# A two-layer convolution kernel: conv taps taken row by row, evacuation ahead of the residual add, mixing further ahead, and stores moved to one queue

## Chip, cores and metric

One core of a Trainium2 chip. The metric is the device time of one launch, in microseconds (us); of several runs the median. Lower is better.

## What is computed

The input x is 16 images of 64 channels, 224 x 224, float32. Two layers follow each other, each with a residual:

```python
# layer 0: group norm (32 groups), then a 3x3 convolution with masked weights
x = x + conv3x3(_gn(x), weight * channel_mask * input_channel_mask) + bias * channel_mask
# layer 1: group norm; on 16 of the 64 channels a 1x31 and a 31x1 depthwise convolution,
# then a 1x1 convolution over all 64 channels and an exact gelu
y = _gn(x)
y1 = dw_31x1(dw_1x31(y[:, :16]))
out = x + gelu(w1 @ concat(y1, y[:, 16:]) + b1)
```

The statistics of a group norm span the whole image, so an image can't enter a layer before the layer before it has seen it all.

## The kernel before

**Tiles.** Each image is cut into an upper and a lower half of 112 rows, which lie in partitions 0 to 63 and 64 to 127 (one channel to a partition). A chunk is four rows of both halves, 128 x 896 values; an image is 28 chunks (`CH`).

**Stages.** The program is a chain of phases with a stage `between` them. In a phase, image n is in its last step (1x1 convolution, gelu, residual: "mix") while image m = n+1 is in its first (3x3 convolution) and image n+2 is read once for its statistics. The first phase (n = -1) has no mix, the phase for n = 14 reads no more statistics, the last (n = 15) has mix alone. So there are one phase without mix, 14 with all three, one with mix and conv, one with mix alone. `between` holds the depthwise convolutions of one image and 12 of the 28 chunks of statistics; in a phase with mix the other 16 follow, with chunks j = 0 to 15.

**What one round j of a phase does**, engine by engine (each runs its own list in order, and semaphores tie the lists together):

- TensorE (PE): `mix_chunk(n, j+1)` (4 matmuls in float32, L561), then `conv_chunk(m, j+2)` (27 taps x 4 quarter-array matmuls, L542). The product is exact enough in float16 by splitting: weights in two parts, the normalised image in `zh` and a rest `zl`, three products in all. `zh` and `zl` are rings of four chunks. The conv has two pairs of PSUM banks (`conv_bank`), used in turn, so conv j+2 waits until chunk j was evacuated (`evac_done`). Mix has one pair, so mix j+1 waits for the gelu of chunk j.
- ScalarE (ACT): `norm(m, j+3)` (L358 writes `zh`, L361 `z32`), which waits for `conv_done` of chunk j, because conv j still reads the last row of the ring slot that is overwritten; then `load_d` in rounds 0, 4, 8, 12 and 16 (L391: the depthwise result of four chunks into `x1`), `restore(n, j)` (L400: the layer input of the 16 special channels back from memory into `x1`; it waits for mix j), the gelu of chunk j (L427, L429), `store` of chunk j-1 for the upper half (L217), `save(m, j-1)` (L384), `load_x` (L223) and `load_stats` (L212) for the lower half each.
- VectorE (DVE): `rest(m, j+3)` (L770, `zl`), `chunk_stats` (L667), `add(j)` (L796: gelu + x + bias; it waits for the gelu and for the landing of the restore), `conv_out(j)` (L804, L807: evacuates conv j from PSUM into `x1`, over the rows that `add(j)` has just read), `x1_stats(j)` (L815).
- SyncE (SP) issues DMAs alone: `store` of the lower half, `load_x` and `load_stats` for the upper half.

`load_stats` of chunk k waits until chunk k-2 has been counted, since its two buffers `xs` are used in turn:

```python
def phase(n, mix, conv, stats):          # scalar engine, cut
    for j in range(CH):
        norm(m, j + 3)
        restore(n, j)                    # waits mix_done
        gelu                             # waits o_out: the store of the same buffer
        store(act, n, j - 1, 0)          # waits sum_done
        save(m, j - 1)                   # waits evac_done
        load_x(act, m, j + 6, (1,))
        load_stats(act, m + 1, j + ahead + 2, (1,))   # waits stat_used
```

The last image, with mix alone, uses four result buffers and four PSUM banks.

Of the kernel before, what the change touches and what calls it, by code (L numbers as in the profile page):

```python
# [16 lines left out]
def conv_preact_kernel(nc, x, w_co, w_ci, bias0, cmask, imask, k_v, k_h, b_h, b_v, w1t, b1,  # L17
# [7 lines left out]
    BL = 4  # L25
# [27 lines left out]
    with ExitStack() as ctx:  # L53
# [77 lines left out]
        conv_done, evac_done = sem("conv_done"), sem("evac_done")  # L131
# [82 lines left out]
        def store(eng, n, j, h):  # L214
            eng.wait_ge(sum_done, n * CH + j + 2)
            r = HH * h + BL * j
            eng.dma_start(out[n][:, r:r + BL, :], result(n, j)[halves[h]]).then_inc(o_out[j % 4], 16)  # L217

# [7 lines left out]
        def _(sp):  # L226
            def load_edge(m, h):
                sp.wait_ge(edge_z32[h], m)
                r = HH - h
                sp.dma_start(xe[halves[h], :], x[m][:, r, :]).then_inc(edge_in[h], 16)  # L230
# [38 lines left out]
            for k in range(SA0 + 2):  # L269
                load_stats(sp, 1, k, both)  # L270
# [12 lines left out]
            def phase(n, mix, conv, stats):  # L283
                m = n + 1
                ahead = SB if mix else SA0
                for j in range(CH):
                    if mix and j:
                        store(sp, n, j - 1, 1)
# [9 lines left out]
                    if stats and j + ahead + 2 < CH:  # L298
                        load_stats(sp, m + 1, j + ahead + 2, (0,))
# [4 lines left out]
                if mix:  # L304
                    store(sp, n, CH - 1, 1)

            def between(n, conv, stats):
# [15 lines left out]
                for c in range(SPLIT - 4):  # L323
                    sp.wait_ge(va_done, n * SPLIT + c + 1)
                    load_plane(c + 4)
                    if stats and c + 4 < SB + 2:
                        load_stats(sp, n + 2, c + 4, both)
# [23 lines left out]
        def _(act):  # L351
            def norm(m, c):
                big = m * CH + c
                act.wait_ge(x_in[c % XS], 32 * (XU * m + c // XS + 1))
                act.wait_ge(conv_done, big + 1)
# [47 lines left out]
            def phase(n, mix, conv, stats):  # L403
                m = n + 1

                for j in range(CH):
# [9 lines left out]
                    if mix:  # L416
                        if j % DG == 0 and j // DG + 2 < CH // DG:
                            load_d(j // DG + 2)
                        restore(n, j)
                        if stats and j < 2:  # L420
                            act.wait_ge(stat_used, (m + 1) * CH + SB + 3)
                        if last(n) and j >= 2:
                            act.wait_ge(o_out[j % 4], 1 + 32 * (OU * n + j // 4))
                        else:
                            act.wait_ge(o_out[(j + 2) % 4], 1 + 32 * (OU * n + (j - 2) // 4 + 1))
                        g, b = result(n, j), mix_bank(n, j)
                        nc.scalar.activation(flat(g[:, 0:2]), ps[:, b, 0:N], ACT.Gelu, bias=col(BU), scale=1.0)  # L427
                        for h in range(2):
                            ins = nc.scalar.activation(flat(g[halves[h], 2:4]), ps[halves[1 - h], b + 1, 0:N],  # L429
                                                       ACT.Gelu, bias=v[halves[h], BU:BU + 1], scale=1.0)  # L430
                        ins.then_inc(gelu_done, 1)
                        if j:
                            store(act, n, j - 1, 0)
# [7 lines left out]
                    if stats and j + ahead + 2 < CH:  # L441
                        load_stats(act, m + 1, j + ahead + 2, (1,))
                if mix:
                    store(act, n, CH - 1, 0)
# [39 lines left out]
        def _(pe):  # L484
            convs, mixes = pe.alloc_register("convs"), pe.alloc_register("mixes")
            pe.reg_mov(convs, EV0 - 1)
            pe.reg_mov(mixes, 1)
# [4 lines left out]
            def wait_turn(sem, at, count):  # L492

                pe.wait_ge(sem, at)
                pe.reg_add(count, count, 1)
# [28 lines left out]
            def conv_chunk(m, c):  # L524
                big = m * CH + c
                upto = big + (1 if c == CH - 1 else 2)
                at = turn(convs, NI * CH + EV0)
                pe.wait_ge(zh_done, upto)
# [414 lines left out]
```

## Time and profile before

| | us |
|---|---|
| median of 3 runs | 4738.5 (4736.9 to 4739.53) |
| the profiled execution | 4753.3 |
| its span, first to last instruction | 4751.4 |
| TensorE busy | 3589.9 (76%) |
| VectorE busy | 3185.6 (67%) |
| ScalarE busy | 2156.5 (45%) |
| DMA moved | 892.63 MB, mean 188 GB/s |
| mean granted TensorE clock | 0.887 of full |

Busy times are averages over unlike stages, so they name a candidate and not a bound. The waits say which engine stood still and who released it, and a timeline of a few chunks shows in what order. Times within the program are from the span's start.

### The profile page before, as it was taken

The numbers are of one execution on the slowest core, as the hardware profiler recorded it, in microseconds if no ns is written. First come the engines' busy times: TensorE is split into PE (matmuls) and PEld (weight loads), VectorE is DVE, ScalarE is ACT, GpSimd is POOL, SyncE is SP. The second block draws the span as 40 slices with busy tenths as digits, with TensorE's granted clock in tenths as the row PEclk, the third lists the DMA queues.
The fourth block names the chain that finished last, engine by engine and source line by source line (L and its number), as shares of the span: only waits on it lengthen the run. The fifth ranks groups of instructions, "written<-read, shape, count | busy, mean of one in ns | idle before, by whom it ended". The sixth has DMA issues, their size and how long they took to land.

```text
span 4751.4 us, 149686 instructions
## 1 busy us (share of the span) xinstructions
PE 3589.9 (76%) x60162; PEld 2566.6 (54%) x60162; DVE 3185.6 (67%) x4936; ACT 2156.5 (45%) x2845; POOL 30.5 (1%) x36
## 2 busy tenths in 40 slices
PE   2887878688786887868778786887868778687874
PEld 1564555555565565555655555564555655555561
DVE  6767767586675766758577675766757677575662
ACT  1334445444454444545444453544535444454544
POOL 0000000000000000000000000000000000000000
PEclk9998989899898998989889898988989889898985
DMA  8768687786877778687786877868687786876656
GB/s 210 183 154 202 168 209 189 185 209 166 212 181 190 204 181 207 172 205 199 192 205 165 214 188 186 210 169 209 177 201 199 191 204 162 206 195 149 153 141 171
DMA packets 414675, 892.63 MB, mean 188 GB/s; under 512 B 85316, under 2 KB 209348, under 8 KB 410308
## 3 DMA queue, kind: packets, MB, share of 16 engines
q10 hardware_dynamic: 214272, 458.97, 38.3%
q1 hardware_dynamic: 199620, 423.09, 35.9%
q8 instruction: 507, 8.31, 0.7%
q14 instruction: 276, 2.26, 0.2%
HBM read 569.77 MB, written 311.95 MB: 186 GB/s over the span
## 4 chain that ended last, share of the span: by engine, by line
issue 90%; PE 3%; DMA 3%; DVE 1%; ACTq 1%; ACT 1%; SPq 1%; POOL 0%; POOLq 0%; DVEq 0%
PE ps L542 2%; DMA x<-s_x_split 1%; ACTq L400 1%; DMA gt<-in_x 1%; PE ps L630 1%; PE ps L632 0%; DVE gt L796 0%; DVE x L807 0%; SPq L237 0%; DMA zt<-s_x_split 0%; DMA s_dw_out<-dwt 0%; PE ps L561 0%; ACT xs L429 0%; DMA x<-s_dw_out 0%; ACTq L391 0%
## 5 line engine op out<-in xcount | busy, mean ns | idle before, releaser
L542 PE MATMUL ps<-zh,wt 64*64 64x448 f16 (+1 forms) x34560 | 1828.2, 365 | 588.9 <-DVE x L807 533.8
L542 PEld LDWEIGHTS ps<-zh,wt 64*64 64x64 f16 x34560 | 1262.4, 115 | 1290.6 <-issue 998.0
L358 ACT ACTIVATE zh<-xt,v 128x896 f16<-128x896 f32 x448 | 509.1, 1136 | 1740.7 <-PE ps L542 1389.3
L542 PE MATMUL ps<-zl,wt 64*64 64x448 f16 (+1 forms) x17280 | 873.8, 336 | 0.0
L796 DVE SCALAR_TENSOR_TENSOR gt<-gt,v,x 128x896 f32<-128x896 f32 x434 | 496.6, 1145 | 497.5 <-DMA x<-s_x_split 435.9
L770 DVE TENSOR_TENSOR zl<-z,zh 128x896 f16<-128x896 f32 x448 | 486.3, 1086 | 458.5 <-ACT z L361 456.0
L542 PEld LDWEIGHTS ps<-zl,wt 64*64 64x64 f16 x17280 | 610.4, 106 | 176.2
L561 PE MATMUL ps<-x,w1n 64*64 64x448 f32 x3584 | 476.8, 596 | 294.1 <-DMA x<-s_dw_out 149.4
L807 DVE SCALAR_TENSOR_TENSOR x<-ps,v,xt 64x448 f32<-64x448 f32 x896 | 612.4, 683 | 13.4
L429 ACT ACTIVATE gt<-ps,v 64x448 f32<-64x448 f32 x868 | 546.3, 629 | 11.1
L815 DVE BATCH_NORM_STATS2 st<-x 128x6 f32<-128x448 f32 x896 | 516.5, 618 | 15.5
L361 ACT ACTIVATE z<-xt,v 128x896 f32<-128x896 f32 x448 | 501.3, 1119 | 0.0
L667 DVE BATCH_NORM_STATS2 st<-xs 128x6 f32<-128x448 f32 (+1 forms) x692 | 395.0, 615 | 59.9 <-DMA xs<-in_x 59.2
L889 DVE TENSOR_TENSOR dwt<-ps,dbias 112x448 f32<-112x448 f32 x256 | 159.2, 622 | 295.1 <-PE ps L632 155.6
L561 PEld LDWEIGHTS ps<-x,w1n 64*64 64x64 f32 x3584 | 147.5, 142 | 383.9 <-issue 353.2
L453 ACT ACTIVATE zt<-zt,bc 112x448 f32<-112x448 f32 x256 | 191.5, 759 | 298.9 <-DMA zt<-s_x_split 272.1
L804 DVE SCALAR_TENSOR_TENSOR x<-ps,v,xt 128x448 f32<-128x448 f32 x448 | 306.1, 683 | 15.0
L427 ACT ACTIVATE gt<-ps,v 128x448 f32<-128x448 f32 x434 | 269.8, 622 | 81.4 <-PE ps L561 40.6
L630 PE MATMUL ps<-toe,zt 112*112 112x127 f32 x1024 | 236.5, 317 | 91.5 <-ACT pa L459 50.9
L630 PE MATMUL ps<-toe,pa 112*112 112x127 f32 x1024 | 210.5, 288 | 42.0 <-DVE dwt L889 41.0
L630 PEld LDWEIGHTS ps<-toe,zt 112*112 112x112 f32 x1024 | 171.6, 206 | 112.2 <-ACT pa L459 71.1
L632 PE MATMUL ps<-toe,zt 112*112 112x127 f32 x1024 | 224.3, 305 | 0.0
(95 smaller groups left out, 1426.9 us busy)
## 6 DMA issues: line engine op xcount, KB each, us to landing
xs<-in_x SPq DMA_DIRECT2D x478, 224.0 KB, 4.4
xt<-in_x SPq DMA_DIRECT2D x454, 224.0 KB, 3.5
xt<-in_x ACTq DMA_DIRECT2D x442, 224.0 KB, 3.7
out_y<-gt ACTq DMA_DIRECT2D x434, 224.0 KB, 3.5
out_y<-gt SPq DMA_DIRECT2D x434, 224.0 KB, 3.3
s_x_split<-x ACTq DMA_DIRECT2D x896, 56.0 KB, 3.4
zt<-s_x_split SPq DMA_DIRECT2D x256, 196.0 KB, 6.2
s_dw_out<-dwt ACTq DMA_DIRECT2D x256, 196.0 KB, 3.4
```

The source lines that it names most:

```text
L358: nc.scalar.activation(zh[:, ring(c), 1:W + 1], xt[:, c % XS], ACT.Identity, bias=col(NB1), scale=col(R1)).then_inc(zh_done, 1)
L361: nc.scalar.activation(z32[:, c % 2], xt[:, c % XS], ACT.Identity, bias=col(NB1), scale=col(R1)).then_inc(z32_done, 1)
L429: ins = nc.scalar.activation(flat(g[halves[h], 2:4]), ps[halves[1 - h], b + 1, 0:N], ACT.Gelu, bias=v[halves[h], BU:BU + 1], scale=1.0)
L542: ins = nc.tensor.matmul(ps[tile_of(h, g), conv_bank(c) + g, e * W:(e + rows) * W], wt[halves[h], hl, 3 * ky + kx, :], zz[halves[h], row:r ...
L561: ins = nc.tensor.matmul(ps[tile_of(h, g), mix_bank(n, j) + g, 0:N], w1n[halves[h], :], x1[halves[h], r:r + 2, :], start=True, stop=True)
L630: nc.tensor.matmul(o[:, m * H:m * H + BAND], planes[0][:, m * HH:(m + 1) * HH], band[:, PAD:TW], start=(m == 0), stop=False, skip_group_ch ...
L667: ins = dve_.bn_stats(st1[:, bass.ds(2 * k + r, 1), :].rearrange("p a s -> p (a s)"), chunk[:, 2 * r:2 * r + 2, :])
L770: dve_.tensor_tensor(zl[:, ring(c), 1:W + 1], z32[:, c % 2], zh[:, ring(c), 1:W + 1], ALU.subtract).then_inc(zl_done, 1)
L796: dve_.scalar_tensor_tensor(result(n, j), result(n, j), col(B0), x1[:, BL * j:BL * j + BL, :], ALU.add, ALU.add).then_inc(sum_done, 1)
L804: dve_.scalar_tensor_tensor(flat(x1[:, r:r + 2, :]), ps[:, b, 0:N], col(SOUT), flat(xt[:, j % XS, 0:2, :]), ALU.mult, ALU.add)
L807: ins = dve_.scalar_tensor_tensor(flat(x1[half, r + 2:r + 4, :]), ps[halves[1 - h], b + 1, 0:N], v[half, SOUT:SOUT + 1], flat(xt[half, j % ...
L815: ins = dve_.bn_stats(st2[:, 2 * j + r, :], x1[:, BL * j + 2 * r:BL * j + 2 * r + 2, :])
```

## The change

Five edits.

1. **Taps by row.** `conv_chunk` runs the nine products of one tap row together (all of `zh`, `zh`, `zl`), and the row that reads the ring slot above comes first (second in every fourth chunk). A new semaphore `conv_top` is raised after that row; `norm` and `rest` wait for it in place of `conv_done`. The conv now starts with its own chunk in the ring and waits for the next chunk only ahead of its last tap row.
2. **Evacuation first.** VectorE's round is `conv_out(j)`, `x1_stats(j)`, `rest(j+3)`, `add(j+1)`, `chunk_stats`, with `add(0)` ahead of the loop.
3. **Mix further ahead.** TensorE runs mix 0, 1, 2 ahead of the loop and then conv j+2, mix j+3. ScalarE runs restore and gelu of chunk 0 ahead of the loop, and of chunk j+1 at the end of round j, behind save, `load_x`, `load_stats` and `load_d`.
4. **Stores.** Both halves of a result are stored from SyncE's queue, none from ScalarE's.
5. **Statistics** are loaded one chunk less far ahead (`ahead + 1` for `ahead + 2`).

```diff
@@ sync
+            def store(n, j):
+                sp.wait_ge(sum_done, n * CH + j + 2)
+                for h, half in enumerate(halves):
+                    r = HH * h + BL * j
+                    sp.dma_start(out[n][:, r:r + BL, :], result(n, j)[half]).then_inc(o_out[j % 4], 16)
@@ scalar, norm
-                act.wait_ge(conv_done, big + 1)
+                act.wait_ge(conv_top, big + 1)
@@ scalar, phase
+                if mix:
+                    gelu(0)
                 for j in range(CH):
...
-                        if j:
-                            store(act, n, j - 1, 0)
                     if conv and j:
                         save(m, j - 1)
...
-                    if stats and j + ahead + 2 < CH:
-                        load_stats(act, m + 1, j + ahead + 2, (1,))
+                    if stats and j + ahead + 1 < CH:
+                        load_stats(act, m + 1, j + ahead + 1, (1,))
+                    if mix:
+                        if j % DG == 0 and j // DG + 2 < CH // DG:
+                            load_d(j // DG + 2)
+                        if j + 1 < CH:
+                            gelu(j + 1)
@@ tensor, conv_chunk
-                pe.wait_ge(zh_done, upto)
+                pe.wait_ge(zh_done, big + 1)
+                pe.wait_ge(zl_done, big + 1 + ZL0)
...
+                rows = (1, 0, 2) if c % 4 == 0 else (0, 1, 2)
+                for q, ky in enumerate(rows):
+                    if q == 2 and c < CH - 1:
+                        at = turn(tails, NI * CH + ZL0 + 2)
+                        pe.wait_ge(zh_done, big + 2)
+                        wait_turn(zl_done, at, tails, 2 if c == CH - 2 else 1)
...
+                    if ky == 0:
+                        ins.then_inc(conv_top, 1)
@@ tensor, phase
                 if mix:
-                    mix_chunk(n, 0)
+                    for j in range(3):
+                        mix_chunk(n, j)
                 for j in range(CH):
-                    if mix and j + 1 < CH:
-                        mix_chunk(n, j + 1)
                     if conv and j + 2 < CH:
                         conv_chunk(m, j + 2)
+                    if mix and j + 3 < CH:
+                        mix_chunk(n, j + 3)
@@ vector, rest
-                dve.wait_ge(conv_done, big + 1)
+                dve.wait_ge(conv_top, big + 1)
@@ vector, phase
+                if mix:
+                    add(0)
                 for j in range(CH):
                     if conv:
+                        conv_out(j)
+                        x1_stats(j)
                         if j + 3 < CH:
                             rest(m, j + 3)
...
+                    if mix and j + 1 < CH:
+                        add(j + 1)
                     if stats and j + ahead < CH:
                         chunk_stats(m + 1, j + ahead)
-                    if mix:
-                        add(j)
-                    if conv:
-                        conv_out(j)
-                        x1_stats(j)
```

**ScalarE, one round of a phase with all three images.** `s_x_split` is the memory that keeps the 16 channels, `in_x` the input, `out_y` the output. Before:

```order
L358 ACTIVATE zh<-xt,v 128x4x224 [waits conv_done,x_in6]
L361 ACTIVATE z<-xt,v 128x896 [waits zl_done]
L395 REGISTER_ALU
L400 DMA x<-s_x_split 16x896 [waits mix_done]
L400 DMA x<-s_x_split 16x896
L427 ACTIVATE gt<-ps,v 128x448 [waits o_out1]
L429 ACTIVATE gt<-ps,v 64x448 x2
L217 ISA [waits sum_done]
L217 DMA out_y<-gt 64x896
L381 REGISTER_ALU
L384 DMA s_x_split<-x 16x896 [waits evac_done]
L384 DMA s_x_split<-x 16x896
```

And now (line numbers of the changed kernel):

```order
L357 ACTIVATE zh<-xt,v 128x4x224 [waits conv_top,x_in5]
L360 ACTIVATE z<-xt,v 128x896 [waits zl_done]
L383 DMA s_x_split<-x 16x896 [waits evac_done]
L383 DMA s_x_split<-x 16x896
L218 ISA [waits evac_done]
L218 DMA xt<-in_x 64x896
L209 REGISTER_ALU
L212 ISA [waits stat_used]
L212 DMA xs<-in_x 64x896
L394 REGISTER_ALU
L399 DMA x<-s_x_split 16x896 [waits sum_done,mix_done]
L399 DMA x<-s_x_split 16x896
```

The restore stood right behind the norm, and save, `xt` and `xs` behind the gelu; now all of these stand ahead of the restore, and the wait for `stat_used` is the last one ahead of it.

**VectorE, one round of the same phase.** Before:

```order
L770 TENSOR_TENSOR zl<-z,zh 128x4x224 [waits z32_done,zh_done,conv_done]
L667 BN_STATS st<-xs 128x6 [waits s_in1]
L667 BN_STATS st<-xs 128x6
L796 SCALAR_TENSOR_TENSOR gt<-gt,v,x 128x896 [waits r_in3,gelu_done]
L804 SCALAR_TENSOR_TENSOR x<-ps,v,xt 128x448 [waits conv_done,sum_done]
L807 SCALAR_TENSOR_TENSOR x<-ps,v,xt 64x448 x2
```

And now:

```order
L818 SCALAR_TENSOR_TENSOR x<-ps,v,xt 128x448 [waits conv_done]
L821 SCALAR_TENSOR_TENSOR x<-ps,v,xt 64x448 x2
L827 REGISTER_ALU
L829 BN_STATS st<-x 128x6 [waits evac_done]
L829 BN_STATS st<-x 128x6
L784 TENSOR_TENSOR zl<-z,zh 128x4x224 [waits z32_done,zh_done,conv_top]
L808 REGISTER_ALU
L810 SCALAR_TENSOR_TENSOR gt<-gt,v,x 128x896 [waits r_in1,gelu_done]
```

The evacuation had the add of its own round ahead of it, and has now the add of the round before.

**TensorE, the start of a phase and its first conv, now** (`w1n` are the weights of the 1x1 convolution):

```order
L497 REGISTER_ALU [waits gelu_done,d_in0]
L574 MATMUL ps<-x,w1n 64x448 x4
L533 REGISTER_ALU [waits zh_done]
L497 REGISTER_ALU [waits evac_done,zl_done]
L552 MATMUL ps<-zh,wt 64x448 x24
L552 MATMUL ps<-zl,wt 64x448 x12
L552 MATMUL ps<-zh,wt 64x448 x24
L552 MATMUL ps<-zl,wt 64x448 x12
L497 REGISTER_ALU [waits zl_done,zh_done]
L552 MATMUL ps<-zh,wt 64x448 x24
L552 MATMUL ps<-zl,wt 64x448 x12
```

Before, the same conv was one run of 72 `zh` and 36 `zl` matmuls behind all its waits; the matmuls are as many, and the wait for the next chunk now stands ahead of the last third.

## Rows read from the trace of the kernel before

**Rows 1.** Page, part 1: busy time, share of the span, instructions.

```profile
PE 3589.9 (76%) x60162; PEld 2566.6 (54%) x60162; DVE 3185.6 (67%) x4936; ACT 2156.5 (45%) x2845; POOL 30.5 (1%) x36
```

**Rows 2.** Waits, whole span: engine and line <- releaser: us in total, times, longest.

```profile
ACT zh L358 <- PE ps L542: 1389.3, 364, 10.1
PE ps L542 <- DVE x L807: 533.8, 296, 7.4
...
DVE gt L796 <- DMA x<-s_x_split: 435.9, 140, 15.3
```

**Rows 3.** Timeline, VectorE, chunks 8 and 9: start, us, operation [idle before <- releaser].

```profile
1005.70 1.15 DVE L667 BATCH_NORM_STATS2 st<-xs 128x6 f32<-128x448 f32 x2
1010.44 1.15 DVE L796 SCALAR_TENSOR_TENSOR gt<-gt,v,x 128x896 f32<-128x896 f32 x1 [3.60 <-DMA x<-s_x_split]
1011.63 0.68 DVE L804 SCALAR_TENSOR_TENSOR x<-ps,v,xt 128x448 f32<-128x448 f32 x1
1012.33 1.38 DVE L807 SCALAR_TENSOR_TENSOR x<-ps,v,xt 64x448 f32<-64x448 f32 x2
...
1015.80 1.15 DVE L667 BATCH_NORM_STATS2 st<-xs 128x6 f32<-128x448 f32 x2
1016.87 1.14 DVE L796 SCALAR_TENSOR_TENSOR gt<-gt,v,x 128x896 f32<-128x896 f32 x1
```

**Rows 4.** Timeline, TensorE, the same stretch.

```profile
1003.35 3.61 PE L542 MATMUL ps<-zh,wt 64*64 64x448 f16 x72 [0.32 <-DVE x L807]
...
1008.48 0.95 PE L561 MATMUL ps<-x,w1n 64*64 64x448 f32 x8
1013.95 5.18 PE L542 MATMUL ps<-zh,wt 64*64 64x448 f16 x72 [4.52 <-DVE x L807]
...
1020.66 0.93 PE L561 MATMUL ps<-x,w1n 64*64 64x448 f32 x8
1021.41 3.61 PE L542 MATMUL ps<-zh,wt 64*64 64x448 f16 x84
```

**Rows 5.** Timeline, ScalarE and its queue (ACTq), the same stretch.

```profile
1002.40 1.14 ACT L358 ACTIVATE zh<-xt,v 128x896 f16<-128x896 f32 x1 [3.44 <-PE ps L542]
1002.45 0.79 ACTq L391 DMA_DIRECT2D x<-s_dw_out  x2
...
1003.79 0.69 ACTq L400 DMA_DIRECT2D x<-s_x_split  x1
```

**Rows 6.** Windows: stretch, us; busy of each engine (x); granted clock, DMA share, GB/s.

```profile
30.00:62.00 32.00, 0.69 (x2) 0.50 (x2) 23.44 (x48) 0.00 (x0) 0.00 (x0) 1.00 1.03 237
...
947.00:1075.00 128.00, 105.12 (x2000) 70.03 (x2000) 101.29 (x144) 63.19 (x81) 0.00 (x0) 0.91 0.80 206
1075.00:1131.00 56.00, 49.64 (x992) 35.22 (x996) 45.44 (x64) 29.90 (x39) 1.45 (x1) 0.97 0.65 168
4113.00:4296.00 183.00, 153.10 (x2980) 103.58 (x2984) 147.37 (x208) 93.62 (x120) 1.46 (x1) 0.93 0.76 195
170.00:231.00 61.00, 53.20 (x1160) 39.52 (x1156) 53.52 (x84) 21.60 (x20) 0.00 (x0) 1.00 0.63 172
```

**Rows 7.** One line's instructions, L400 (the restore), whole span: issue to landing.

```profile
DMA to landing us min/median/max: 1.9/2.8/7.6
```

**Rows 8.** Page, part 6: DMA issues, KB each, median us to landing.

```profile
xs<-in_x ACTq DMA_DIRECT2D x214, 224.0 KB, 4.8
```

**Rows 9.** Timeline, TensorE, start of the phase around 937 us.

```profile
943.42 1.77 PE L561 MATMUL ps<-x,w1n 64*64 64x448 f32 x8 [4.49 <-ACT gt L429]
```

**Rows 10.** Timeline, VectorE, last image: two adds twelve chunks apart.

```profile
4667.60 2.21 DVE L796 SCALAR_TENSOR_TENSOR gt<-gt,v,x 128x896 f32<-128x896 f32 x2 [6.22 <-DMA x<-s_x_split]
...
4714.05 2.22 DVE L796 SCALAR_TENSOR_TENSOR gt<-gt,v,x 128x896 f32<-128x896 f32 x2 [6.88 <-DMA x<-s_x_split]
```

**Rows 11.** Page, part 5: the gelu's two groups, busy, mean ns.

```profile
L429 ACT ACTIVATE gt<-ps,v 64x448 f32<-64x448 f32 x868 | 546.3, 629 | 11.1
...
L427 ACT ACTIVATE gt<-ps,v 128x448 f32<-128x448 f32 x434 | 269.8, 622 | 81.4 <-PE ps L561 40.6
```

More of the change, by code:

```diff
@@ L268, in _ @@
             load_edge(0, 0)
-            for k in range(SA0 + 2):
+            for k in range(SA0 + 1):
                 load_stats(sp, 1, k, both)
@@ L286, in phase @@
                 for j in range(CH):
-                    if mix and j:
-                        store(sp, n, j - 1, 1)
+                    if mix:
+                        store(n, j)
                     if conv:
@@ L297, in phase @@
                                 load_edge(m + 1, 0)
-                    if stats and j + ahead + 2 < CH:
-                        load_stats(sp, m + 1, j + ahead + 2, (0,))
+                    if stats and j + ahead + 1 < CH:
+                        load_stats(sp, m + 1, j + ahead + 1, (0,))
                     if not mix and j == 1:
@@ L325, in between @@
                     load_plane(c + 4)
-                    if stats and c + 4 < SB + 2:
+                    if stats and c + 4 < SB + 1:
                         load_stats(sp, n + 2, c + 4, both)
@@ L404, in phase, with gelu @@
                 m = n + 1
+                def gelu(j):
+                    restore(n, j)
+                    if stats and j < 2:
+                        act.wait_ge(stat_used, (m + 1) * CH + SB + 3)
+                    if last(n) and j >= 2:
+                        act.wait_ge(o_out[j % 4], 1 + 32 * (OU * n + j // 4))
+                    else:
+                        act.wait_ge(o_out[(j + 2) % 4], 1 + 32 * (OU * n + (j - 2) // 4 + 1))
+                    g, b = result(n, j), mix_bank(n, j)
+                    nc.scalar.activation(flat(g[:, 0:2]), ps[:, b, 0:N], ACT.Gelu, bias=col(BU), scale=1.0)
+                    for h in range(2):
+                        ins = nc.scalar.activation(flat(g[halves[h], 2:4]), ps[halves[1 - h], b + 1, 0:N],
+                                                   ACT.Gelu, bias=v[halves[h], BU:BU + 1], scale=1.0)
+                    ins.then_inc(gelu_done, 1)
+                if mix:
+                    gelu(0)
                 for j in range(CH):
@@ L415, in phase @@
                             norm_edge(m, 0)
[L416 to L431, printed above, removed]
-                        if j:
-                            store(act, n, j - 1, 0)
                     if conv and j:
@@ L440, in phase @@
                     ahead = SB if mix else SA0
-                    if stats and j + ahead + 2 < CH:
-                        load_stats(act, m + 1, j + ahead + 2, (1,))
-                if mix:
-                    store(act, n, CH - 1, 0)
+                    if stats and j + ahead + 1 < CH:
+                        load_stats(act, m + 1, j + ahead + 1, (1,))
[4 more added lines that the diff above has]
+                            gelu(j + 1)
                 if conv:
@@ L484, in _ @@
         def _(pe):
[L485 removed]
+            convs, tails, mixes = (pe.alloc_register(name) for name in ("convs", "tails", "mixes"))
             pe.reg_mov(convs, EV0 - 1)
+            pe.reg_mov(tails, ZL0 + 2)
             pe.reg_mov(mixes, 1)
```

42 lines of the change are left out of this document (18 added, 24 removed).

## The prediction

> **What bounds the kernel now.** I read the page's busy times first. TensorE is busy 76% and VectorE 67% [rows 1], so neither is full, and the chain of waits on the page is 90% "issue" and names no bound. The sums of the waits do [rows 2]: ScalarE waits 1389 us for the conv before it may normalise the next chunk, TensorE waits 534 us for the evacuation, and VectorE waits 436 us for the restored channels ahead of its add. The timeline shows that these are one loop. Chunk 8 of an image: conv 8 ends, and at 1002.40 ScalarE may start its norm; only behind it are the two restores of chunk 8 issued, the second at 1003.79 [rows 5]. It lands 6.6 us later, since at 1010.44 the add starts that waited 3.60 us for it; the evacuation of conv 8 stands behind that add in VectorE's list, at 1011.63 to 1013.71 [rows 3]; and conv 10 starts at 1013.95, having waited 4.52 us, at the lower clock: its first 72 matmuls take 5.18 us instead of 3.61 [rows 4]. So from the end of a conv to the start of the conv after next there are norm, restore, landing, add and evacuation, while TensorE has only one conv and one mix to do in that time.
>
> What the engines would need: TensorE 5.13 us for a conv (1003.35 to 1008.48) and 0.75 for a mix (1020.66 to 1021.41), 5.88 a chunk [rows 4]. VectorE 6.43 with statistics (1010.44 to 1016.87), of which 1.07 are the statistics, so 5.36 without [rows 3]. I cut windows at the evacuations of chunks 0, 16 and 24: 128 us for 16 chunks (8.0 each, with statistics), 56 for the next eight (7.0); in the image that has no statistics beside it chunks 0 to 24 take 183 us (7.6) [rows 6]. That image has less work for VectorE and no less time for its first chunks, so the loop bounds it, not the work. The DMA engines are 0.80 busy at 206 GB/s in the first stretch [rows 6], and 16 rounds of 1.72 MB (the input twice 0.459, out 0.459, 0.344 of small ones) in 128 us are about that.
>
> **The change, part by part.**
>
> *Taps by row, finer waits.* No matmul is added. The norm may start two thirds of a conv earlier (one third in every fourth chunk), so its 2.3 us and the rest behind it leave the path. The wait in the middle of the conv is for a chunk that is then ready some 5 us ahead; ScalarE's norm, VectorE's rest and TensorE's last third would have to be late by that to show. The extra wait may leave a gap in the pipe: rows show conv following mix with none [rows 4], so I take 0; 0.1 us at 28 chunks of 16 images, 45 us, is its upper bound, where TensorE is the bound.
>
> *Evacuation first.* The evacuation of conv j (2.08 us, rows 3) starts as soon as that conv ends. Conv j+2 needs it only after mix, conv, mix, 6.6 us later: 4.5 us of slack where there was none. Late next is `add(j+1)`, 4.17 us into the round (1011.63 to 1015.80, [rows 3]), and behind it the statistics, 2.26 us together.
>
> *Restore and gelu at the end of ScalarE's round.* Without statistics, the restore of chunk j+1 waits for mix j+1, 0.8 us after conv j ends, is issued by 1.6 and lands with the median of 2.8 [rows 7] near 4.2, just when the add wants it; VectorE has 0.5 us a chunk to spare and TensorE 4.5, so TensorE bounds: 5.95 us a chunk, with 0.07 for joints. With statistics it is another matter. The restore stands behind `load_stats`, which waits for the statistics at the end of VectorE's previous round. That closes a **new loop within VectorE's round**: call its start S. At S+0.2 `xs` is issued (0.5), then two restores (0.8), the second at S+1.1; it lands; add and statistics take 2.26, and the next round starts. No row shows a restore right behind an `xs`, so I bound it. At best it lands in 2.8, at S+3.9, and nothing waits: 6.43 a chunk. At worst: behind the 448 KB of `load_d` it took 6.6 [rows 3, 5], 3.8 more than the median, so behind 224 KB half of that, 4.7: S+5.8, 8.1 a chunk. I take S+5.3, 7.6 a chunk, nearer the worse end, since `xs` itself, issued at S+0.2, lands 4.8 later [rows 8] and the restore shares its queue. The Trainium skill (DMA: Bandwidth & Descriptors, Queues, rings and completion order) says that on each DMA engine descriptors are consumed in ring order; that speaks against this edit, and the trace agrees in the 6.6 us. The same page (Anatomy of one DMA) puts a transfer at 2.0 us plus bytes over 436 GB/s, an estimate of only 0.5 us for the `xs` ahead; by that the sum would be the fast rival's below.
>
> *`load_d` moved behind `load_stats`.* In rounds 4, 8, 12 (and 0) two more issues (0.79, [rows 5]) and 448 KB stand ahead of the restore: second restore at S+1.9, landing 6.6 later plus 0.4 for the `xs`, S+8.9, so 11.2 us for such a round (10.8 to 11.9).
>
> *Stores.* ScalarE loses one issue and the wait for the add; SyncE gains one, 0.5 us, with two or three others in 6 us. Bytes are the same. One queue alone moved 237 GB/s at the start of the program [rows 6], so I cost this at nothing in the common phases. In the last image it counts: there four chunks take 15.5 us (46.45 for 12, [rows 10]), with ScalarE's list waiting for each add before it issues the store. Without that: gelu 0.62 + 2 x 0.63 = 1.9 [rows 11] plus about 1.0 for issues, 2.9 a chunk, 11.6 for four; seven times 3.9 is 27, I take **-25**.
>
> *Statistics loaded one chunk later.* Still issued 11 us ahead of use, against 4.8 to land [rows 8]; nothing.
>
> **The sum**, against the profiled 4753.3 us. For each of 14 images:
> - chunks 0 to 16: round 0 is 10 (restore 1 stands behind `load_d`), 3 x 11.2, 11 x 7.6, round 15 has no `load_stats`, 6.4: 133.6 for 128, **+5.6**.
> - chunks 16 to 24: 8 x 5.95 = 47.6 for 56, **-8.4**. The long restore of round 16 costs VectorE 4 us, and TensorE's slack covers it.
> - start: mix 1 waits 4.49 us for gelu 0 as before [rows 9], but the first restore no longer has a third `load_d` ahead, so evacuation 0 starts 2.7 earlier: **-2.7**. End: the norm of the next image still waits for its statistics, but evacuation stands ahead of that wait: **-3**.
>
> Together -8.5, times 14: **-119**. The image without statistics: 10 + 23 x 6.0 = 148 for 183, and -5 at its ends: **-40**. The first phase, ten chunks in 61 us [rows 6], 6.1 each, falls to VectorE's 5.36 over some twelve undisturbed chunks: **-9**. Last image -25. Sum -193: 4560 profiled. The profiled run stands 14.8 over the median, so **4545 us**.
>
> **Rivals.**
> - *Fast:* the restore is not held up, 6.43 a chunk with statistics and 10.8 with `load_d`. Chunks 0 to 16 take 119.5, -8.5; per image -22.6, times 14 is -316, with -74 for the rest -390: 4348. For it: median landing 2.8, ScalarE's queue carries less. Against: `xs` right ahead.
> - *Nearly given back:* landing at the upper bounds, 8.1 and 11.9, 141.2 us, +13.2; per image -0.9. With -74, and 20 lost to gaps within the conv: 4668 in the median.
> - *Slower:* the new loop through `load_stats` and restore costs more than the old one. Place: ScalarE's queue in rounds 1 to 14. Against 128 us the other terms give 14.1 us an image and 5.3 more from the rest, so it decides once a common round passes 8.7 us, landing at S+6.4. At 9.0, with 13 for `load_d`, the stretch is 154.4, +26.4, per image +12.3, times 14 +172, less 74: +98, 4837. For it: SyncE's stores (448 KB) are issued just ahead of S, and longest landings are 7.6 [rows 7]. Against: less is in ScalarE's queue than before.
> - *Nothing happens:* DMA bandwidth bounds already. Against: 237 GB/s and more were moved, 206 are [rows 6].
>
> **How the numbers follow.** Forecast 0.55, fast 0.22, nearly given back 0.10, slower 0.10, nothing 0.03. The range reaches three quarters of the way to the fast rival's end (4348) and just past the nearly-given-back one (4668): 4400 to 4700. About 0.2%, 10 us, is what a measurement can tell: faster 0.87, same 0.03, slower 0.10.
>
> **What would show it.** TensorE's wait for the evacuation falls from 534 us to a third, ScalarE's norm waits for far less; VectorE's wait ahead of the add stays large, moved to rounds 1 to 14 of each phase, with some 4 to 5 us every fourth chunk. Chunks 0 to 16 near 134 us, 16 to 24 near 48, the image without statistics near 148. The forecast is wrong if chunks without statistics don't come down to 6, or if the restore behind `xs` lands in under 3 us or over 5.

## The result and the profile after

The changed kernel takes 4853.5 us (median of 4 runs, 4850.1 to 4861.1), the kernel before 4738.2 (4 runs, 4736.9 to 4739.5): the ratio is 1.025 (95% interval 1.023 to 1.026). It is slower, where faster was forecast with a chance of 0.87. The time lies 153 us above the range, and within 17 us of the "slower" rival's 4837.

The page's busy times, of after (as [rows 1]):

```profile
PE 3650.7 (75%) x60162; PEld 2654.7 (55%) x60162; DVE 3142.7 (65%) x4937; ACT 2184.3 (45%) x2845; POOL 17.7 (0%) x36
```

The matmuls are as many, and VectorE is busy for less. The waits of after (engine and line <- releaser: us in total, times, longest), beside [rows 2]:

```profile
ACT gt L414 <- issue: 1285.6, 262, 8.7
...
DVE gt L810 <- DMA x<-s_x_split: 868.8, 261, 14.1
...
PE ps L574 <- ACT gt L416: 697.1, 266, 6.5
...
ACT zh L357 <- PE ps L552: 80.0, 47, 8.1
...
PE ps L552 <- DVE x L821: 29.0, 18, 8.9
```

The two waits that the change aimed at are gone: the norm's wait for the conv fell from 1389 to 80 us, and the conv's wait for the evacuation from 534 to 29. The wait of the add for the restored channels has doubled (436 to 869), and another has grown from 122 us: TensorE's mix waits for the gelu (L574, 697 us). Mix has one pair of PSUM banks that only the gelu empties, and the gelu now stands at the end of ScalarE's round, behind the restore. The first row is ScalarE's side of it: 1286 us ahead of the gelu in which its own list of waits and issues holds it ("issue" names no engine).

Windows of after, cut at the evacuations of chunks 0, 16 and 24 of the image at 954 us (columns as in [rows 6]):

```profile
954.50:1111.00 156.50, 114.61 (x1980) 76.02 (x1980) 101.12 (x145) 66.39 (x83) 0.00 (x0) 0.85 0.72 174
1111.00:1157.60 46.60, 45.34 (x951) 32.60 (x946) 44.15 (x65) 32.41 (x40) 0.55 (x1) 1.00 0.77 203
```

Chunks 16 to 24, without statistics, got faster (46.6 for 56 us). Chunks 0 to 16, with them, take 156.5 for 128, at a granted clock of 0.85 for 0.91. The DMA engines moved less there, 174 GB/s at a share of 0.72 for 206 at 0.80: bandwidth is not what ran out.

The starts of all evacuations, read from the timeline of each kernel, give the same picture over the whole program. Means over the 14 images with statistics, in us, then the rest:

| stretch | before | after | difference | predicted |
|---|---|---|---|---|
| chunks 0 to 16 | 127.3 | 156.3 | +29.0 | +5.6 |
| chunks 16 to 24 | 55.2 | 46.4 | -8.8 | -8.4 |
| chunks 24 to 27, and 27 to the next image's first | 105.4 | 98.4 | -7.0 | -5.7 |
| sum of one image | | | +13.2 | -8.5 |
| 14 images | | | +185 | -119 |
| image without statistics and its ends | | | -48 | -40 |
| first phase, chunks 0 to 27 | 191.5 | 178.4 | -13 | -9 |
| last image, first add to the end | 99.1 | 79.9 | -19 | -25 |

The rest is -2 ahead of the first evacuation; together +103, which is what the spans differ by (4854.2 and 4751.4).

One round of the slow stretch, timeline of after, VectorE, ScalarE and the queues, rows of other work left out (start, us, operation [idle before <- releaser]):

```profile
1010.38 1.15 DVE L810 SCALAR_TENSOR_TENSOR gt<-gt,v,x 128x896 f32<-128x896 f32 x1 [2.80 <-DMA x<-s_x_split]
...
1011.45 1.15 DVE L681 BATCH_NORM_STATS2 st<-xs 128x6 f32<-128x448 f32 x2
...
1011.70 1.22 SPq L226 DMA_DIRECT2D out_y<-gt  x2
...
1012.51 0.67 DVE L818 SCALAR_TENSOR_TENSOR x<-ps,v,xt 128x448 f32<-128x448 f32 x1
...
1012.76 0.48 ACTq L212 DMA_DIRECT2D xs<-in_x  x1
...
1013.16 0.52 SPq L218 DMA_DIRECT2D xt<-in_x  x1
...
1013.39 1.25 ACTq L399 DMA_DIRECT2D x<-s_x_split  x2
...
1013.92 0.52 SPq L212 DMA_DIRECT2D xs<-in_x  x1
...
1019.78 1.15 DVE L810 SCALAR_TENSOR_TENSOR gt<-gt,v,x 128x896 f32<-128x896 f32 x1 [3.02 <-DMA x<-s_x_split]
...
1020.85 1.15 DVE L681 BATCH_NORM_STATS2 st<-xs 128x6 f32<-128x448 f32 x2
...
1021.91 0.67 DVE L818 SCALAR_TENSOR_TENSOR x<-ps,v,xt 128x448 f32<-128x448 f32 x1
```

This is the prediction's loop, with S = 1012.51. The statistics end at S, the `xs` is issued at S+0.25 and the two restores right behind it. Their landing, in the rows of L399 in 1012 to 1016 us, and over the whole span (for the 1.9/2.8/7.6 of [rows 7]):

```profile
DMA to landing us min/median/max: 4.8/5.1/5.5
...
DMA to landing us min/median/max: 1.9/4.6/8.8
```

The second restore, issued near S+1.7, takes 5.5 to land, the add starts at S+7.27, and add and statistics take 2.13: the next round starts at S+9.40. The round is typical: over the 154 common rounds of the 14 images (1 to 3, 5 to 7, 9 to 11, 13 and 14) the second restore is issued at S+1.7 and takes 5.4 to land, in the median. In a round with `load_d` 448 KB more stand ahead:

```profile
1031.27 0.67 DVE L818 SCALAR_TENSOR_TENSOR x<-ps,v,xt 128x448 f32<-128x448 f32 x1
...
1042.53 1.15 DVE L810 SCALAR_TENSOR_TENSOR gt<-gt,v,x 128x896 f32<-128x896 f32 x1 [7.02 <-DMA x<-s_x_split]
...
1044.66 0.67 DVE L818 SCALAR_TENSOR_TENSOR x<-ps,v,xt 128x448 f32<-128x448 f32 x1
```

That round is 13.4 us; over the 42 such rounds the second restore takes 8.5 to land in the median. In this image the eleven common rounds average 9.3 and the three with `load_d` 13.2.

### The profile page after: what moved, and what is told of

Its sections match the earlier page's. It is cut to its first block, busy times and chain, and to the rows that moved or that the text cites. A ratio compares the mean times of both kernels' runs of the same rounds, so it can differ in the third digit from the quotient of the medians.

```text
span 4854.2 us, 150897 instructions
## 1 busy us (share of the span) xinstructions
PE 3650.7 (75%) x60162; PEld 2654.7 (55%) x60162; DVE 3142.7 (65%) x4937; ACT 2184.3 (45%) x2845; POOL 17.7 (0%) x36
## 3 DMA queue, kind: packets, MB, share of 16 engines
q1 hardware_dynamic: 234260, 522.44, 43.5%
q14 instruction: 276, 2.26, 0.2%
## 4 chain that ended last, share of the span: by engine, by line
issue 90%; DMA 3%; PE 3%; ACTq 1%; DVE 1%; SPq 1%; ACT 1%; POOL 0%; POOLq 0%; DVEq 0%
DMA x<-s_x_split 2%; PE ps L552 1%; DMA gt<-in_x 1%; ACTq L399 1%; PE ps L644 1%; PE ps L646 0%; PE ps L574 0%; DVE st L681 0%; SPq L238 0%; DMA s_dw_out<-dwt 0%; DMA x<-s_dw_out 0%; ACT gt L416 0%; POOL v L336 0%; ACTq L390 0%; DMA zt<-s_x_split 0%
## 5 line engine op out<-in xcount | busy, mean ns | idle before, releaser
L552 PE MATMUL ps<-zh,wt 64*64 64x448 f16 (+1 forms) x34560 | 1994.8, 360 | 84.8 <-issue 48.0
L552 PEld LDWEIGHTS ps<-zh,wt 64*64 64x64 f16 x34560 | 1337.0, 114 | 662.7 <-issue 371.8
L574 PE MATMUL ps<-x,w1n 64*64 64x448 f32 x3584 | 560.5, 696 | 853.7 <-ACT gt L416 697.1
L552 PE MATMUL ps<-zl,wt 64*64 64x448 f16 (+1 forms) x17280 | 1122.1, 349 | 1.7 <-issue 1.7
L552 PEld LDWEIGHTS ps<-zl,wt 64*64 64x64 f16 x17280 | 680.4, 111 | 188.2 <-issue 27.5
L574 PEld LDWEIGHTS ps<-x,w1n 64*64 64x64 f32 x3584 | 136.4, 153 | 1023.8 <-issue 1006.6
L821 DVE SCALAR_TENSOR_TENSOR x<-ps,v,xt 64x448 f32<-64x448 f32 x896 | 611.7, 683 | 13.2
L416 ACT ACTIVATE gt<-ps,v 64x448 f32<-64x448 f32 x868 | 545.7, 629 | 10.8
L818 DVE SCALAR_TENSOR_TENSOR x<-ps,v,xt 128x448 f32<-128x448 f32 x448 | 301.2, 672 | 10.8 <-PE ps L560 2.4
```

The source lines that it names most:

```text
L552: ins = nc.tensor.matmul(ps[tile_of(h, g), conv_bank(c) + g, e * W:(e + nr) * W], wt[halves[h], hl, 3 * ky + kx, :], zz[halves[h], row:row ...
L574: ins = nc.tensor.matmul(ps[tile_of(h, g), mix_bank(n, j) + g, 0:N], w1n[halves[h], :], x1[halves[h], r:r + 2, :], start=True, stop=True)
L818: dve_.scalar_tensor_tensor(flat(x1[:, r:r + 2, :]), ps[:, b, 0:N], col(SOUT), flat(xt[:, j % XS, 0:2, :]), ALU.mult, ALU.add)
L821: ins = dve_.scalar_tensor_tensor(flat(x1[half, r + 2:r + 4, :]), ps[halves[1 - h], b + 1, 0:N], v[half, SOUT:SOUT + 1], flat(xt[half, j % ...
```

## The experiments

Times are medians in us; the ratio is to the kernel before on the same chip. Kernels e1 to e4 ran together (before 4741.3), e5 to e8 (4753.6), and e9 to e12 (4745.6). "Chunks 0 to 16" is the mean over the 14 images with statistics in the profiled execution.

| kernel | time | ratio (95%) | chunks 0 to 16 |
|---|---|---|---|
| e1 after, ScalarE's statistics loads behind the gelu | 4172.7 | 0.883 (0.880 to 0.886) | 107.7 |
| e2 after, ScalarE waits but SyncE issues the load | 4387.0 | 0.928 (0.925 to 0.930) | 122.0 |
| e3 after, `load_d` ahead of the statistics' load | 4623.1 | 0.976 (0.974 to 0.978) | 139.7 |
| e4 before, with taps by row alone | 4748.0 | 1.002 (1.000 to 1.003) | 127.2 |
| e5 after, upper store on ScalarE, head of round | 5873.0 | 1.234 (1.232 to 1.237) | 182.9 |
| e6 e1 with the old taps and waits | 4446.5 | 0.935 (0.934 to 0.937) | 115.5 |
| e7 e1 with VectorE's old order | 5002.8 | 1.054 (1.050 to 1.057) | 157.6 |
| e8 e1, upper store on ScalarE, head of round | 5777.2 | 1.214 (1.212 to 1.217) | 175.7 |
| e9 e1, `load_d` behind the gelu too | 4153.6 | 0.876 (0.874 to 0.879) | 106.1 |
| e10 e1, restore and gelu right behind the norm | 4209.6 | 0.887 (0.885 to 0.890) | 110.8 |
| e11 e1, SyncE loads all statistics | 4198.0 | 0.885 (0.883 to 0.887) | 108.8 |
| e12 e1, upper store on ScalarE, behind the gelu | 4192.1 | 0.884 (0.882 to 0.886) | 107.4 |

### Opening the loop: e1, e2, e3

e1 moves three lines, and nothing else:

```diff
-                    ahead = SB if mix else SA0
-                    if stats and j + ahead + 1 < CH:
-                        load_stats(act, m + 1, j + ahead + 1, (1,))
                     if mix:
                         if j % DG == 0 and j // DG + 2 < CH // DG:
                             load_d(j // DG + 2)
                         if j + 1 < CH:
                             gelu(j + 1)
+                    ahead = SB if mix else SA0
+                    if stats and j + ahead + 1 < CH:
+                        load_stats(act, m + 1, j + ahead + 1, (1,))
```

> The changed kernel with ScalarE's load_stats moved behind the restore and gelu of the same round; nothing else. Theory A (the loss is a loop within VectorE's round, closed by the wait for stat_used ahead of the restore in ScalarE's list): restores are issued before the round starts, chunks 0 to 16 fall from 156 us to 116-122, 4290 to 4370 us. Theory B (contention: both halves of a store and all loads fall together whatever the order): chunks 0 to 16 stay over 145, above 4750 us.

It took 4172.7, 681 us less than after and 12% less than before. The expectation of the loop (theory A) held against that of contention (theory B), and the gain is larger than it gave. Waits and windows of e1, chunks 0 to 16 and 16 to 24:

```profile
ACT gt L414 <- issue: 396.7, 191, 4.7
...
PE ps L574 <- ACT gt L416: 223.0, 108, 4.6
```

```profile
857.50:965.80 108.30, 99.46 (x1984) 69.71 (x1984) 100.35 (x146) 66.52 (x83) 0.00 (x0) 0.95 0.94 253
965.80:1012.30 46.50, 45.22 (x948) 32.57 (x944) 44.05 (x65) 32.43 (x40) 0.55 (x1) 1.00 0.75 202
```

The same bytes go at 253 GB/s, and VectorE is busy 100.35 of 108.3 us, TensorE 99.46. In a common round VectorE waits for nothing, so its work is the bound there. A round of e1:

```profile
903.42 1.05 ACTq L399 DMA_DIRECT2D x<-s_x_split  x2
...
903.90 1.15 DVE L810 SCALAR_TENSOR_TENSOR gt<-gt,v,x 128x896 f32<-128x896 f32 x1
...
906.02 0.67 DVE L818 SCALAR_TENSOR_TENSOR x<-ps,v,xt 128x448 f32<-128x448 f32 x1
906.27 0.48 ACTq L212 DMA_DIRECT2D xs<-in_x  x1
...
910.19 1.14 DVE L810 SCALAR_TENSOR_TENSOR gt<-gt,v,x 128x896 f32<-128x896 f32 x1
...
912.31 0.67 DVE L818 SCALAR_TENSOR_TENSOR x<-ps,v,xt 128x448 f32<-128x448 f32 x1
```

The restore issued at 903.42 is the one that the add at 910.19 uses, 6.8 us later, and no add waits: the round is 6.29.

e2 keeps the wait in its old place and takes the issue and its 224 KB away from ScalarE's queue (SyncE loads both halves):

```diff
@@ sync, phase
-                        load_stats(sp, m + 1, j + ahead + 1, (0,))
+                        load_stats(sp, m + 1, j + ahead + 1, both)
@@ scalar, phase
                     if stats and j + ahead + 1 < CH:
-                        load_stats(act, m + 1, j + ahead + 1, (1,))
+                        k = j + ahead + 1
+                        act.wait_ge(stat_used, (m + 1) * CH + k - (4 if k < early(m + 1) + 2 else 2) + 4)
```

> ScalarE keeps its wait for the statistics at the same place, but SyncE issues both halves of the load. It tells the wait (theory A1) from the 224 KB ahead in ScalarE's own queue (theory A2). A1: the restore still starts at the round's start and lands near 5 us after it, a common round falls only from 9.3 to 7.5-8.5 us, 4550 to 4750 us. A2: the queue was most of it, rounds under 7 us, under 4500 us.

4387.0 is under the 4500 of A2, and the common rounds average 6.7, under its 7: the queue was most of it. The wait alone still costs something, since e1 is faster. Of the 681 us between after and e1, the issue and the bytes ahead of the restore are 466 (4853 to 4387; by the ratios 9.7 points) and the wait is 214 (4.5 points); in the rows, chunks 0 to 16 go from 156.3 to 122.0 and then to 107.7. With the wait alone most rounds are 6.3 to 7.7, and those with `load_d` 10 to 13.

The restores of e2 say what the `xs` ahead of them did. The second restore of the 154 common rounds is issued at S+0.6 for S+1.7 in after, and takes 3.7 us to land for 5.4 (medians): 1.1 us are the earlier issue and 1.7 us the landing, although SyncE issues the same 224 KB in the same round. Over the whole span (1.9/4.6/8.8 in after):

```profile
DMA to landing us min/median/max: 1.9/3.2/8.4
```

e3 puts `load_d` ahead of the wait for the statistics, two lines moved up:

```diff
+                    if mix:
+                        if j % DG == 0 and j // DG + 2 < CH // DG:
+                            load_d(j // DG + 2)
                     ahead = SB if mix else SA0
                     if stats and j + ahead + 1 < CH:
                         load_stats(act, m + 1, j + ahead + 1, (1,))
-                    if mix:
-                        if j % DG == 0 and j // DG + 2 < CH // DG:
-                            load_d(j // DG + 2)
```

> load_d moved ahead of load_stats, so that its 448 KB start some 2 us before the wait ends. Theory A: common rounds stay at 9.3 us, the three long rounds fall from 13.4 to 10-11.5 us, so 6 to 10 us an image, 4710 to 4770 us. Theory B: no change.

4623.1: the direction held and the size was too small. The rounds with `load_d` fell to 7.6 to 8.5, below the common ones (9.0 to 10), which is more than the expectation gave them; the common ones stayed as in after. In these rounds the `xs` stands right ahead of the restore as before, but SyncE's `xt` and `xs` are issued at S+1.4 and S+2.2, for S+0.6 and S+1.4 in the common ones, and the second restore takes 4.4 to land, for 5.4 (medians). So what SyncE issues at the same time seems to lengthen the landing too; no run moves that alone.

### The parts of the change: e4, e6, e7

e4 is the kernel before with edit 1 alone.

```diff
-                act.wait_ge(conv_done, big + 1)
+                act.wait_ge(conv_top, big + 1)
...
-                dve.wait_ge(conv_done, big + 1)
+                dve.wait_ge(conv_top, big + 1)
```

(with the new `conv_chunk` and its waits).

> The kernel before with the taps by row and conv_top alone. If the order of the taps costs TensorE something (gaps in the middle of a conv), this is slower than before by up to 45 us. If not, the restore is tied to mix_done and starts 0.2 us earlier, and load_d, which waits for nothing, starts 3 us earlier: 4520 to 4720 us.

The ratio of 1.002 (1.000 to 1.003) is no measurable change: neither the gain nor the 45 us that I had kept as a bound for gaps in the pipe (for which no row stood). Its waits:

```profile
DVE gt L808 <- DMA x<-s_x_split: 608.7, 188, 15.7
ACT zh L358 <- PE ps L551: 553.6, 182, 7.1
PE ps L551 <- DVE x L819: 527.5, 288, 10.1
...
ACT gt L427 <- PE ps L573: 327.8, 143, 13.9
```

The norm's wait fell from 1389 to 554 us, and the time came back as waits for the restore (436 to 609) and for the mix (L427, 41 to 328). TensorE's wait for the evacuation stayed (534 and 528), as it would if the add ahead of it sets that evacuation.

e6 is e1 with edit 1 undone:

```diff
-                act.wait_ge(conv_top, big + 1)
+                act.wait_ge(conv_done, big + 1)
```

(with the old `conv_chunk`, and the same in `rest`).

> Experiment 1 (statistics load behind the gelu, 4173 us) with the taps in the old order and the old waits for conv_done. If the finer waits matter, the norm starts up to 3.5 us later, so save, load and restore too: VectorE waits for restores, 4250 to 4450 us. If they don't, 4173 us within 1%.

4446.5, 274 us above e1 (against their own kernels before 0.935 and 0.883, 5.2 points). Finer waits, worth nothing alone, are worth that once the other loops are open. The norm's wait for the conv is back (673 us).

e7 is e1 with edit 2 undone:

```diff
-                if mix:
-                    add(0)
                 for j in range(CH):
                     if conv:
-                        conv_out(j)
-                        x1_stats(j)
...
-                    if mix and j + 1 < CH:
-                        add(j + 1)
                     if stats and j + ahead < CH:
                         chunk_stats(m + 1, j + ahead)
+                    if mix:
+                        add(j)
+                    if conv:
+                        conv_out(j)
+                        x1_stats(j)
```

> Experiment 1 with VectorE's round in the old order (rest, statistics, add j, evacuate j). Restores are early now, so the add has nothing to wait for; the evacuation starts after rest, statistics and add, 3.3 us later in the round. With 4.5 us of slack on TensorE that is hidden: 4173 us within 2%. If the order itself was the gain, over 4350 us.

5002.8 is far above the 4350 from which the order itself was to be the gain, so the slack on TensorE did not hide it. Rounds of about 10 us, in the timeline of e7:

```profile
1006.83 1.15 DVE L681 BATCH_NORM_STATS2 st<-xs 128x6 f32<-128x448 f32 x2 [3.30 <-DMA xs<-in_x]
...
1009.20 1.22 SPq L226 DMA_DIRECT2D out_y<-gt  x2
...
1013.89 0.63 ACT L414 ACTIVATE gt<-ps,v 128x448 f32<-128x448 f32 x1 [4.80 <-DMA out_y<-gt]
1014.17 0.48 ACTq L212 DMA_DIRECT2D xs<-in_x  x1
...
1017.35 1.15 DVE L681 BATCH_NORM_STATS2 st<-xs 128x6 f32<-128x448 f32 x2 [4.01 <-DMA xs<-in_x]
```

As these rows read, another loop closed: statistics, add, store, landing of the store, the gelu that reuses its buffer, and behind it the load that the next statistics wait for. With the add at the end of the round before, as in e1, the store has the evacuation's time to land. No run takes this loop apart, so it is a reading, not shown. Edits 3 and 5 were undone in no run, so what each is worth is open.

### Where a store may stand: e5, e8, e12

e5 and e8 (after, and e1) return the upper half's store to ScalarE, at the head of the round:

```diff
@@ scalar, phase, behind norm(j + 3)
+                    if mix:
+                        act.wait_ge(sum_done, n * CH + j + 2)
+                        act.dma_start(out[n][:, BL * j:BL * j + BL, :], result(n, j)[halves[0]]).then_inc(o_out[j % 4], 16)
                     if conv and j:
                         save(m, j - 1)
```

> The changed kernel with the upper half of a result stored from ScalarE's queue again, at the head of its round ahead of save. It tests what the 448 KB burst in SyncE's queue does to the landing of the restore. Theory B (the burst on SyncE's queue is what makes the restore land 5.5 us after its issue): common rounds fall from 9.3 to under 8.5 us, 4650 us or less. Theory A (the wait ahead of the restore and the bytes ahead of it in its own queue): those are unchanged, within 1.5% of 4853 us, rather slower.

> Experiment 1 with the upper half of a result stored from ScalarE's queue again. ScalarE gets back an issue (0.5 us) and a wait for the add of the last round, ahead of save and restore. Theory: VectorE's add of round j-1 then holds the restore of round j+1 back to near the old place: 4250 to 4500 us, and the last image is slower by some 20 us. If stores were free to stand anywhere: 4173 us within 1%.

5873.0 and 5777.2, 23% and 21% slower than before. Both lie outside what either theory gave: e5 was to be within 1.5% of 4853 or faster, e8 4250 to 4500. Since a new loop hides all else, e5 doesn't tell what the stores on SyncE's queue do to the restore. In e8 every round is a loop again:

```profile
1206.22 1.15 DVE L812 SCALAR_TENSOR_TENSOR gt<-gt,v,x 128x896 f32<-128x896 f32 x1 [7.96 <-DMA x<-s_x_split]
...
1207.54 0.56 ACTq L433 DMA_DIRECT2D out_y<-gt  x1
...
1211.19 1.01 ACTq L398 DMA_DIRECT2D x<-s_x_split  x2
...
1216.58 1.15 DVE L812 SCALAR_TENSOR_TENSOR gt<-gt,v,x 128x896 f32<-128x896 f32 x1 [3.98 <-DMA x<-s_x_split]
```

ScalarE waits for the sum before it issues the restore that the next sum needs: add, store, save, `xt`, restore, landing, 10.4 us. The landing is not what grew: the second restore takes 4.4 us in e8's common rounds and 4.7 in e1's (of which 98 have a landing on record), but it is issued at S+3.4, where e1 issues it 2.1 before S (medians). e12 asks whether the store may be in that queue at all: the lines of e8 behind `gelu(j + 1)`.

```diff
                         if j + 1 < CH:
                             gelu(j + 1)
+                    if mix:
+                        act.wait_ge(sum_done, n * CH + j + 2)
+                        act.dma_start(out[n][:, BL * j:BL * j + BL, :], result(n, j)[halves[0]]).then_inc(o_out[j % 4], 16)
```

> Experiment 1 with the upper half of a result stored from ScalarE's queue, but behind the gelu of the round and not at its head. It tells the wait's place from the queue. If the 5777 us of experiment 8 came from the wait for the add ahead of the restore, this is 4173 us within 2%. If the queue's bytes did it, over 4700 us.

4192.1, within 0.5% of e1, with chunks 0 to 16 as in e1; the last image takes 103 us for 80, as e8's expectation had it. The same store with the same wait on the same queue costs 1600 us or nearly nothing, by its place. The place moved the wait and the 224 KB together; that the wait did it rests on the times of issue and landing above.

### Refinements: e9, e10, e11

e9 has `gelu(j + 1)`, then `load_d`, then the statistics' load. e10 has restore and gelu right behind the norm and all else behind them. e11 drops ScalarE's wait and issue, and SyncE loads both halves (in part; e9 against e1, e11 against after):

```diff
@@ e9
-                        if j % DG == 0 and j // DG + 2 < CH // DG:
-                            load_d(j // DG + 2)
                         if j + 1 < CH:
                             gelu(j + 1)
+                        if j % DG == 0 and j // DG + 2 < CH // DG:
+                            load_d(j // DG + 2)
@@ e11
-                        load_stats(sp, m + 1, j + ahead + 1, (0,))
+                        load_stats(sp, m + 1, j + ahead + 1, both)
```

> Experiment 1 with load_d behind the restore and gelu as well, ahead of load_stats. In experiment 1 a round with load_d takes 8.0 us against 6.3. Theory (the restore pays for what stands ahead of it in its queue): these rounds fall to 6.3-6.8, some 5 us an image, 4080 to 4130 us. If the 448 KB cost bandwidth and not order, the time is as before, 4173 within 0.5%.

> Restore and gelu right behind the norm; save, load_x, load_d and load_stats all behind them. Theory A allows no more than the last stalls of VectorE ahead of its add (190 us in sum in experiment 1): 4020 to 4120 us. Against it: xt and xs are then issued later, and the save of the last chunk; if they become late, over 4173 us.

> The changed kernel with both halves of the statistics loaded by SyncE, so ScalarE neither waits for the statistics nor issues them, and load_d stands ahead of the restore. Theory A: as experiment 1, 4173 us within 2%, the 224 KB having only changed queue. If SyncE's queue (1.15 MB a round) is too full, statistics come late and it takes over 4260 us.

e9 is the fastest, 4153.6, with 19 us gained on e1 (31 by the ratios, which set each against its own kernel before) and not the 40 and more expected: the `load_d` rounds did fall, from about 8 to between 6.3 and 6.6 in the image that I read, but its round 1 takes 10.8. A window of 116 us of that image, most of it behind round 1, shows little left to win there:

```profile
864.00:980.00 116.00, 110.65 (x2296) 81.01 (x2292) 109.94 (x158) 73.95 (x92) 0.00 (x0) 1.00 0.95 262
```

TensorE and VectorE are each busy for 95% of it. e10 is 56 us slower than e9: what stands behind the gelu there (save, `xt`, the statistics) is issued later, as the expectation's second reading had it; which of them costs it is not shown. e11 agrees with e1 to 0.6%, so which engine loads the statistics does not matter once the restore isn't behind the load.

## Why the prediction was wrong

**The step that failed is the size of the new loop.** The prediction named it (S, `xs`, two restores, landing, add, statistics) and took 7.6 us. Measured are 9.3 to 9.4, by its three terms: the second restore is issued near S+1.7, not 1.1 (each issue takes 0.4 to 0.8 here); it lands 5.5 later, not 4.2; add and statistics take 2.13, not 2.26. Most of the miss is the landing. Rounds with `load_d` take 13.2, not 11.2. Eleven times 1.7 and three times 2.0 are 25 us; less 1.5, by which round 0 came under its estimate, they are the 23.4 by which chunks 0 to 16 were missed. Over fourteen images that is 328 us, more than the 308 between forecast and result, since most other stretches came out better than forecast.

**Its upper bound was no bound.** The 8.1 came from half of what 448 KB had added to one landing. That counted only what stands ahead in ScalarE's queue. But the end of a round of VectorE releases several things within 2 us: in the timeline SyncE issues 448 KB of stores 0.8 us before S, `xt` at S+0.6 and `xs` at S+1.4, and ScalarE its `xs` at S+0.25. The loads' landings grew in after, by the page's issues:

```profile
xs<-in_x SPq DMA_DIRECT2D x463, 224.0 KB, 5.5
xt<-in_x SPq DMA_DIRECT2D x454, 224.0 KB, 5.2
...
xs<-in_x ACTq DMA_DIRECT2D x229, 224.0 KB, 5.4
```

Before, these three took 4.4, 3.5 and 4.8 (the last in [rows 8]); the stores' landings did not grow (3.3 and 3.5 before, 2.9 after). I had the stores as a point for the slower rival, and "less in ScalarE's queue" against it, and let the second outweigh the first without a price for either. That e2 recovers 466 us by leaving the issue and 224 KB out of ScalarE's queue, with the same bytes moved by SyncE, shows that the place ahead of the restore cost more than the wait did. The ring order that the Trainium skill states (DMA: Bandwidth & Descriptors, Queues, rings and completion order) therefore bore on the case as the prediction said. The same page's estimate of 0.5 us for the `xs` ahead, by which the fast rival came out, did not hold: the landing without it is 3.7 (e2) and with it 5.4, so 1.7. The page gives its sum for a transfer issued by GpSimd, which none of these is.

**The price near the decision point was not followed up.** The text put that point at 8.7 us a round against a forecast of 7.6 with 8.1 as its worst, and gave it 0.10. With 1.1 us between forecast and sign, and longest landings of 7.6 in the rows [rows 7], that was too little: the slower rival had the mechanism and, with 9.0 and 13 a round, nearly the size. (The nearly-given-back rival's terms add up to 4672, not 4668; it changes nothing.)

**What held.** Chunks 16 to 24 take 46.4 us (forecast 47.6), the ends of an image -7.0 (-5.7), the last image -19 (-25), the first phase -13 (-9). TensorE's wait for the evacuation fell by more than was forecast (to 29 us, where a third of 534 was given), and the forecast's own test (wrong if the restore behind `xs` takes over 5 us) gave the verdict. "Gap in the conv: 0" stands: in e1 a whole conv takes 5.14 us at the full clock (902.04 to 907.18), where it took 5.13 before [rows 4]. e4 alone would not show it, since its TensorE waits anyway.

**A window misread.** The stretch of 183 us in [rows 6] that the prediction took for the image without statistics has 208 VectorE instructions, as many as 144 and 64 of the two windows above it: it is the last image with statistics. The right stretch of before is this one:

```profile
4385.40:4574.50 189.10, 154.59 (x2984) 104.47 (x2988) 129.36 (x170) 92.21 (x118) 0.00 (x0) 0.92 0.63 150
```

After, the same chunks take 145.6, so 43.5 us were gained where the forecast had 35 from chunks and 5 from ends. The argument drawn from it (less work and no less time, so a loop bounds it) holds with the right row as well.

**The fast rival** was right about what an open loop gives, and low in size: e1 runs chunks 0 to 16 in 107.7 where it had 119.5, mostly since its `load_d` rounds take 8.1 instead of 10.8 and its round 0 7.4 instead of 10. Fourteen times 11.8 is 165 of the 175 us between its 4348 and 4173.

So the expected gain turned into a new wait: the change opened the loop through TensorE and closed one through ScalarE's list of issues. That this loop is the cause is settled by e1, e2 and e11. How its landing of 5.4 us comes about is settled in part: 1.7 are the `xs` ahead in the same queue (e2), and the share of SyncE's transfers is open.

## What to carry to other kernels

When a transfer is moved in an engine's list, write down every wait and every transfer that now stands ahead of it, and follow each wait back: if it leads to the engine that waits for the transfer, it is a loop, and its period is the sum around it. Price such a loop with all that is released at about the same time, on the other queues too, and take the longest landing of the trace as its upper end, not a fraction of one. An edit's worth depends on which loops are open: finer conv waits gave 0 alone and 270 us beside e1, and one store moved by a few lines gave 1600.

## What the runs showed that I had not expected

- The DMA engines moved 253 GB/s in e1 and 262 in e9 at a share of 0.94 to 0.95, for the same transfers that went at 206 and a share of 0.80 before. In after they moved 174 GB/s and yet the loads took longer to land than before, so longer landings did not come from more bytes in the time.
- A 56 KB restore lands in a median of 2.8 us in before. In after the two restores of a common round, behind one 224 KB load and while others are issued in the same 2 us, take 4.7 and 5.4, and behind `load_d` as well 7.7 and 8.5 (medians).
- The granted clock is a victim too: in chunks 0 to 16 it fell from 0.91 to 0.85 as TensorE waited more, and is 0.95 in e1. In after, the 24 matmuls behind a wait of 4.61 us take 2.49 us (the 1.2 GHz level), where the next 24 take 1.32:

```profile
1007.74 1.77 PE L574 MATMUL ps<-x,w1n 64*64 64x448 f32 x8 [4.61 <-ACT gt L416]
...
1009.26 2.49 PE L552 MATMUL ps<-zh,wt 64*64 64x448 f16 x24
...
1012.59 1.32 PE L552 MATMUL ps<-zh,wt 64*64 64x448 f16 x24
```
